# A Mamba block with a feed-forward layer: gate order, transposes and the normalisation of spilled rows rearranged

### What is the reference?

```python
# per core: x is [2048, 4096] f32
proj = x @ in_proj_w.T                      # gate 4096 | hbc 6144 | dt 64
xBC  = silu(conv4(hbc));  y = ssm_scan(xBC, softplus(dt + bias), A_log) + D * x_part
yn   = y * rsqrt(mean_per_group(y*y) + eps) * norm_weight * silu(gate)
x1   = layernorm(x + yn @ out_proj_w.T)     # first big product after the scan ("mat 0")
top1 = argmax(x1 @ gate_w.T)
ffn  = x1 @ W_up.T + lora_delta(x1, top1)   # second one ("mat 1")
out  = layernorm(x1 + ffn)
```

### What does the change do?

Four things are altered together.

1. The gates of the second tile (32 to 63), half of them taken ahead of group 0's rows and half at group 4, are all taken at group 4; two weight loads are issued after groups 0 and 1, and three others at groups 5 to 7 (they were at 2 to 4).
2. The `gy` steps (transposed loads of `y`) are planned at half the spacing and the second tile's start at +12.2 units (it was +22.7); the `gm` steps have 0.6 units of spacing (it was 0.9). The first scan unit and the first convolution steps are planned 3 units later.
3. The 24 spilled pieces of row blocks 8 to 10 of the last matrix (`late`) leave the common list. They were loaded by SyncE, normalised by ScalarE and stored by ScalarE's queue; GpSimd now does all three for them, one after another, with the same three buffers.
4. For the blocks that stay in SBUF, VectorE has six of eight pieces (it had five) and ScalarE two; the buffers that are used again wait for pairs of stores. `rows_h` (L975) is issued ahead of a row block's statistics on ScalarE.

```diff
-    steps += [(t_gate + 0.1 + 0.7 * ic, 1, ("gy", 0, ic)) for ic in range(0, 32, 2)]
-    steps += [(t_gate + 6.1 + 0.9 * ic, 1, ("gm", ic)) for ic in range(32)]
-    steps += [(t_gate + 22.7 + 0.7 * ic, 1, ("gy", 1, ic)) for ic in range(0, 32, 2)]
+    steps += [(t_gate + 0.1 + 0.35 * ic, 1, ("gy", 0, ic)) for ic in range(0, 32, 2)]
+    steps += [(t_gate + 6.1 + 0.6 * ic, 1, ("gm", ic)) for ic in range(32)]
+    steps += [(t_gate + 12.2 + 0.35 * ic, 1, ("gy", 1, ic)) for ic in range(0, 32, 2)]
...
-    gates_at[0] = list(range(32, 48))
-    gates_at[4] = list(range(48, 64))
+    gates_at[4] = list(range(32, 64))
...
-            w_at[2 + (k - 8) if k < 11 else last_use[NB - 7]].append(k)
+            w_at[5 + (k - 8) if k < 11 else last_use[NB - 7]].append(k)
...
+            if (mat, c // 8) == (1, 1):
+                late += [(mat, c, b) for b in range(8)]
+                continue
...
     def on_vector(b):
-        return b in (0, 2, 4, 6, 7)
+        return b not in (2, 5)
...
         if c >= 12 and b >= 6:
-            e.wait_ge(d_zo[(11, 2 * (c - 12) + b - 6) if c < 15 else (12, b - 6)], 16)
+            e.wait_ge(d_zp[c - 12], 32)
...
-        for k in range(2, 8):
+        for k in range(2, 6):
             load_w(e, k)
...
+            if G < 2:
+                load_w(e, 6 + G)
+            if M1 <= G + 1 < NG:
+                rows_h(G + 1)
             if end_of[mat, c] == G:
...
-            if M1 <= G + 1 < NG:
-                rows_h(G + 1)
...
+        def load_late(j):                      # at the end of GpSimd's program
+            mat, c, b = late[j - NJ]
+            if j < NJ + 3:
+                e.wait_ge(d_lo[j % 3], 16 * lo_count(j - 3))
+            else:
+                e.wait_ge(d_po[j % 3], 16 * ((j - NJ) // 3))
+            g = G_of[mat, b, c]
+            e.wait_ge(d_rs[g % 4], 16 * spills(g % 4, g))
+            e.dma_start(lr[j % 3], rows(z_sp, DM, c * 128, 128, b * 512, 512)).then_inc(d_pl[j % 3], 16)
+
+        load_late(NJ)
+        load_late(NJ + 1)
+        for k, (mat, c, b) in enumerate(late):
+            j = NJ + k
+            if k + 2 < len(late):
+                load_late(j + 2)
+            n = mat * 16 + c
+            e.wait_ge(d_pl[j % 3], 16 * (k // 3 + 1))
+            e.wait_ge(v_nb, n + 1)
+            e.wait_ge(AS.sem, AS.at(n, "rstd"))
+            e.tensor_scalar(lr[j % 3], lr[j % 3], rstd[n], nmr[n], ALU.mult, ALU.add).then_inc(g_o, 1)
+            e.wait_ge(g_o, k + 1)
+            e.dma_start(rows(out_tm, DM, c * 128, 128, b * 512, 512), lr[j % 3]).then_inc(d_po[j % 3], 16)
```

More of the change, by code:

```diff
@@ L286, in build_mamba @@
     d_ht = [sem(f"d_ht{i}") for i in range(2)]
-    d_zo = {key: sem("d_zo%d_%d" % key) for key in [(11, b) for b in range(6)] + [(12, 0), (12, 1)]}
+    d_zp = [sem(f"d_zp{i}") for i in range(4)]
+    d_zo = {(11, b): d_zp[b // 2] for b in range(6)}
+    d_zo.update({(12, b): d_zp[3] for b in range(2)})
     d_end = sem("d_end")
@@ L309, in build_mamba @@
     v_seq = Seq(sem("v_seq"))
-    VS_free = sem("v_ones")
+    g_o = sem("g_o")
+    d_pl = [sem(f"d_pl{i}") for i in range(3)]
+    d_po = [sem(f"d_po{i}") for i in range(3)]
     a_gt, v_gt = sem("a_gt"), sem("v_gt")
@@ L375, in build_mamba @@
     t_first = 4.0 * (hbc_done[0] + 1)
-    t_unit = [t_first + 14 + (4.0 * NM - t_first - 66) / NU * u for u in range(NU)]
+    t_unit = [t_first + 17 + (4.0 * NM - t_first - 69) / NU * u for u in range(NU)]
     steps = []
@@ L391, in build_mamba @@
     steps += [(t_tab + 24, 1, ("tab", 0)), (t_first + 1, 1, ("hb", 0)), (t_first + 1.1, 1, ("hb", 1))]
-    steps += [(t_first + 6 + k, 1, ("conv", k)) for k in range(6)]
-    steps += [(t_first + 7.3 + k, 1, ("tr", k)) for k in range(5)]
+    steps += [(t_first + 9 + k, 1, ("conv", k)) for k in range(6)]
+    steps += [(t_first + 10.3 + k, 1, ("tr", k)) for k in range(5)]
     steps += [(t_tab - 2, 1, ("mvz",)), (t_tab + 23.5, 1, ("mvw",)), (t_tab + 26.5, 1, ("mv", 0)), (t_tab + 26.6, 1, ("mv", 1))]
@@ L476, in build_mamba @@
     now_at = {G: [] for G in range(NG)}
-    loaded = []
+    loaded, late = [], []
     G, room = 0, 0.0
@@ L489, in build_mamba @@
                 loaded.append((mat, c, b))
-                room += 0.8 if (mat, c // 8) != (1, 1) else 0.4
+                room += 0.8
                 if room >= 1.0:
@@ L494, in build_mamba @@
     NJ0 = 128
+    NJ = len(loaded)
     done_at = {j: G for G in jobs_at for j in jobs_at[G]}
@@ L716, in sync_prog @@
         for i in range(3):
-            e.wait_ge(d_lo[i], 16 * sum(j % 3 == i for j in range(NJ0, len(loaded))))
-        for key in d_zo:
-            e.wait_ge(d_zo[key], 16)
+            e.wait_ge(d_lo[i], 16 * sum(j % 3 == i for j in range(NJ0, NJ)))
+            e.wait_ge(d_po[i], 16 * (len(late) // 3))
+        for s in range(4):
+            e.wait_ge(d_zp[s], 32)
         e.wait_ge(d_end, 16 * (5 * 8 - len(d_zo)))
```

### Where does the old version spend its time?

How to read it: one execution, slowest core, us unless ns; L and a number is a source line. 1 busy time by engine, 2 the same in 40 slices (tenths; PEclk the granted TensorE clock), 3 DMA queues, 4 the chain that set the end, 5 groups by cost and what they waited for, 6 DMA issues and landing times.

```text
span 4306.8 us, 67454 instructions; the slowest of 8 cores (4289.6 to 4306.8 us)
## 1 busy us (share of the span) xinstructions
PE 4203.0 (98%) x21312; PEld 1941.8 (45%) x21312; DVE 1885.8 (44%) x3278; ACT 1450.7 (34%) x2483; POOL 965.3 (22%) x1179
## 2 busy tenths in 40 slices
PE   6999999999999999999999799999999999999996
PEld 3444444444444444444444344444444444444443
DVE  0256666666666666666663243322212211221122
ACT  0035555555555555555553021111110222122213
POOL 1024444444444444444444100000000000000000
PEclk9999999999999999999999999999999999999998
DMA  9767777767777686777745876768785888567757
GB/s 164 162 110 128 120 123 122 124 121 125 122 125 123 119 129 117 126 126 117 126 93 114 202 210 187 203 193 225 213 215 171 218 211 217 161 222 220 225 175 230
DMA packets 546966, 692.67 MB, mean 161 GB/s; under 512 B 269432, under 2 KB 388856, under 8 KB 519992
## 3 DMA queue, kind: packets, MB, share of 16 engines
q1 hardware_dynamic: 442344, 292.57, 29.3%
q0 software_dynamic: 39904, 177.91, 28.7%
q10 hardware_dynamic: 64368, 217.87, 14.9%
HBM read 646.35 MB, written 223.87 MB: 202 GB/s over the span
## 4 chain that ended last, share of the span: by engine, by line
PE 94%; DMA 3%; SPq 1%; ACT 1%; DVE 0%; issue 0%; POOL 0%; ACTq 0%; another core or an unknown queue 0%; DVEq 0%; POOLq 0%
PE PS L745 50%; PE PS L842 39%; PE PS L790 1%; DMA AR<-xt 1%; SPq L548 1%; PE PS L804 1%; PE PS L811 1%; PE PS L798 1%; DMA out_tm<-AR 1%; PE PS L833 1%; DMA AR<-z_sp 1%; PE PS L755 0%; PE PS L866 0%; DMA AR<-wu_bf 0%; DMA hbc_sp<-AR 0%
## 5 line engine op out<-in xcount | busy, mean ns | idle before, releaser
L745 PE MATMUL PS<-AR 128*128 128x512 bf16 x10240 | 2256.1, 379 | 24.2 <-DMA AR<-xt 22.6
L842 PE MATMUL PS<-AR 128*128 128x512 bf16 x8192 | 1795.2, 380 | 30.6 <-DVE AR L1192 29.1
L745 PEld LDWEIGHTS PS<-AR 128*128 128x128 bf16 x10240 | 1001.7, 98 | 1218.2 <-issue 29.8
L842 PEld LDWEIGHTS PS<-AR 128*128 128x128 bf16 x8192 | 802.2, 98 | 1000.5 <-issue 44.2
L1192 DVE TENSOR_TENSOR AR<-PS,AR 128x512 f32<-128x512 f32 x256 | 177.0, 691 | 1276.3 <-PE PS L842 1236.6
L1112 DVE SCALAR_TENSOR_TENSOR AR<-AR 128x256 f32<-128x256 bf16 x1152 | 578.2, 510 | 172.2 <-ACT AR L888 88.9
L1050 DVE CAST AR<-PS 128x512 bf16<-128x512 f32 x320 | 219.5, 686 | 354.6 <-PE PS L745 354.0
L1345 POOL TENSOR_TENSOR AR<-AR 128x512 f32<-128x512 f32 x128 | 161.7, 1263 | 928.2 <-DVE AR L1155 928.2
L1368 POOL DMA_DIRECT2D AR<-loraB_st x16 | 7.9, 492 | 1593.7 <-PE PS L842 1593.7
L1127 DVE TENSOR_SCALAR AR<-PS 128x512 f32<-128x512 f32 x256 | 164.9, 686 | 305.0 <-PE PS L790 305.0
L975 ACT ACTIVATE AR<-AR 128x512 f32<-128x512 f32 x128 | 104.0, 814 | 541.6 <-DVE AR L1192 472.2
(11 more groups left out here) (98 smaller groups left out, 1968.6 us busy)
## 6 DMA issues: line engine op xcount, KB each, us to landing
AR<-win_t POOLq DMA_DIRECT2D x160, 512.0 KB, 8.3
AR<-wo_bf ACTq DMA_DIRECT2D x64, 1024.0 KB, 7.2
AR<-r_sp SPq DMA_DIRECT2D x256, 256.0 KB, 4.8
AR<-wu_bf ACTq DMA_DIRECT2D x64, 1024.0 KB, 7.0
wo_bf<-wout_t POOLq DMA_DIRECT2D x64, 512.0 KB, 9.2
wu_bf<-wup_t POOLq DMA_DIRECT2D x64, 512.0 KB, 9.2
AR<-xn SPq DMA_DIRECT2D x128, 256.0 KB, 4.5
r_sp<-AR ACTq DMA_DIRECT2D x128, 256.0 KB, 2.9
```

The costliest lines, as they stand in the source:

```text
L745: mm = e.matmul(ps[0:128, 0:TT], wcols(i, dc), xsl(it, dc), start=(dc == 0), stop=(dc == 31))
L842: mm = e.matmul(ps[0:128, 0:512], ych(c, dc), w[:, k * 512:(k + 1) * 512], start=(dc == 0 and mat == 0), stop=(dc == 31))
```

### What were the times without the change?

| what | value |
|---|---|
| median of the runs | 4308.05 us (lowest 4306.22) |
| the profiled execution's own time | 4308.4 us |
| its span, slowest core (5) | 4306.8 us |
| spans of the eight cores | 4289.6 to 4306.8 us |
| PE / DVE / ACT / POOL busy | 4203.0 / 1885.8 / 1450.7 / 965.3 us |
| chain that ended last, PE's share | 94% |

### What happened to the run time?

Run time went up by 0.71%.

The kernel takes 4342.11 us (median) against 4309.47 us before: ratio 1.0071, 95% interval 1.0051 to 1.0091. That is 33 us slower, under 1%. The profiled execution took 4343.7 us.

What follows compares the result with a forecast made beforehand. TensorE was taken to bound nearly the whole span, so only its stalls and the tail could give time. 27 us won at the gates less 16 given back by GpSimd's chain, 11 us net, gave 4297 us, 8 in 10 between 4268 and 4325.

Steps and rivals of the forecast that it cites:

- TensorE's stall of 29 us came from VectorE's order, and would go: Groups 0 to 7: with all 32 gates at group 4, VectorE frees the banks at once; 27 us counted of 29.07.
- If transposes and gate loads land in time: Condition on the gate gain at groups 0 to 7: then nearly the whole stall goes, 27 us, TensorE ending at 4245 us.
- A turn of GpSimd at 5.6 us, ending 51 us behind TensorE: Tail: 24 pieces with a store's flight in every turn, 134 us, ending about 4296 us; the old tail was 35 us.
- 0.4 us counted for semaphores: Tail: part of GpSimd's 5.6 us turn, beside load issue 0.5, arithmetic 1.26, store issue 0.5 and flight 2.9 us.
- The way to a slower kernel: Tail: stores fly 4.5 us beside the kept blocks' bursts, a turn is 7.2 us, kernel about 4335 us; no chance of its own.
- Less work on ScalarE and SyncE: Tail: both lose the spilled pieces and the blocks kept in SBUF finish earlier, but they no longer set the end.

### Why was the prediction wrong?

The forecast was 4297 us with a range to 4325; measured were 4342.1 us. The main cause of the slowdown is the new end: GpSimd takes its 24 spilled pieces one after another with the flight of a store inside every turn. With that part alone added to the kernel before, the time rose from about 4305 us to 4332.1 us. The other parts did not pay for it, since their gain did not reach the slowest core: with the end put back and the rest of the change kept, the kernel took 4308.0 us, as before.

- **That TensorE's stall of 29 us came from VectorE's order, and would go.** Right in the mechanism. The forecast was that VectorE, held by sixteen gates ahead of group 0's rows, kept the PSUM banks, and that gates at group 4 would free them. On the best core (4) groups 0 to 7 ran 60.44 us without a break and TensorE ended 26 us earlier; 27 us were counted. That is the upper end: four other cores without a long wait for weights (1, 2, 3, 7) ended 10 to 22 us earlier. Their stall had been 21 to 26 us, and part of it came back at group 8, where the gates pace the matmuls and the granted clock was 0.66 to 0.83 between 2480 and 2500 us.
- **"If transposes and gate loads land in time", all cores gain 27 us.** This is the larger miss. The condition was stated and not priced. With transposed loads planned at half the spacing, six cores issued the last one between 2414.6 and 2421.4 us, where it had been 2448 to 2456 us on all eight. On cores 0 and 5 it came only at 2455.3 and 2452.4 us: their last loads meet the 1 MB weight loads and hold SyncE's queue, on core 5 for 43 us where core 4 has 12; the residual rows behind them and a weight load that ScalarE now issues behind group 0 come late, and TensorE waits 28.9 us for weights on core 5. Its matmuls of the big products also took 8.7 us more than before (1803.9 against 1795.2 us), at a lower granted clock around the waits, a term that the sum did not have. It ended at 4281.6 us on the slowest core where 4245 us had been forecast: 37 of the 45 us between forecast and measurement. The metric is the slowest core, and with eight cores one nearly always falls behind. Two runs show what it takes: with the old spacing of the transposed loads no core fell far behind (4324 and 4328 us in two executions), and with weight loads held until the transposed loads had landed none did either (4316.9 us).
- **A turn of GpSimd at 5.6 us, ending 51 us behind TensorE.** The mechanism was right and the sum too small. TensorE's end was followed by 60.5 us. The arithmetic took 0.77 us and not the 1.26 us of the two-input add it was priced by. But from the issue of a store to the next load's issue it took 4.3 us in the mean (0.60 us of issue and 76.8/21 = 3.7 us of waiting), where 0.5 + 2.9 us had been counted by the median of the residual stores, and 0.57 us passed between the arithmetic and its store. A turn with such a wait, 21 of the 24, was 6.2 us, and from the first scaled piece to the end GpSimd took 142.6 us (4342.1 - 4199.5), not 134 us. That is 9 us more. The 0.4 us counted for semaphores was an assumption; the 0.57 us in front of the store alone is more. The Trainium skill's page "DMA: Bandwidth & Descriptors", section "Anatomy of one DMA — SWDGE (gpsimd) path", gives about 2.0 us plus bytes over 436 GB/s for a transfer from GpSimd, by which 256 KB would be 2.6 us as an estimate. The quickest stores of this chain, 2.37 us, lie near that; the slowest, 6.80 us, does not.
- **The way to a slower kernel**, stores that fly 4.5 us beside the bursts and 4335 us in all, named the right wait but not the larger cost: the stores came 5.87 us apart and not 7.2 us, and the rest of the way to 4342 us came from the core that fell behind.
- **Less work on ScalarE and SyncE.** It gave nothing at the end, since GpSimd's chain outlasts the kept blocks. With the next load issued behind a piece's arithmetic and store, everything else the same, stores were 4.25 us apart instead of 5.87 us, the end came 23.6 us behind TensorE, and the kernel took 4300.0 us. In this order GpSimd's chain is no loss against the old end: the kernel ended 20.4 to 27.2 us behind TensorE on the eight cores, and 28.2 to 35.7 us in the kernel before. In the whole time a gain is not shown, since 4300.0 us against the 4308.0 us with the old end lies within the spread of the runs.

With the end put back and the weight loads held, the kernel took 4287.7 us, 0.4% under the kernel before (about 4305 us beside it): the gates' new place and the closer spacing are worth some 17 us when the two kinds of load are kept apart. GpSimd's chain in the better order together with the weight loads held was not run. What picks the core that falls behind stays open. In the kernel before, the slowest transposed load took 22.2 to 25.1 us to land on every core, so the meeting itself is not new; that the wait for VectorE hid it there was not tested. Why the closer spacing makes it better on most cores and worse on single ones was not tried further.

### What carries over to other kernels?

In a loop with a few buffers on one in-order queue, ask for each wait what stands behind it: a wait for the last store placed ahead of the arithmetic puts the whole flight into every turn, and the same call a few lines later hides it. Price the flight from the stretch in which the loop will run, not from the median. When the slowest of several cores is the metric, a gain that depends on transfers landing in time is worth only what the unluckiest core gets; keep large loads from meeting the transfers that the queue behind them waits for.

### What did the runs show of the hardware?

How the last transposed loads and the weight loads of 1 MB share the DMA engines differs from core to core. In the same 48 us (2408 to 2456) of the changed kernel, queues on core 5 and then on core 4 (packets, MB, share of 16 engines' time):

```profile
q1 hardware_dynamic: 6391, 1.69, 75.4%
q10 hardware_dynamic: 864, 6.29, 44.7%
```
```profile
q10 hardware_dynamic: 1088, 7.21, 42.5%
q1 hardware_dynamic: 9773, 3.65, 38.5%
```

q1 is SyncE's queue, with the transposed loads; q10 is ScalarE's, with the weights. A packet of q1 held an engine for 0.754 x 16 x 48 us / 6391 = 91 ns on core 5 and 30 ns on core 4, and the core moved less in all: 167 GB/s against 314 GB/s. With the weight loads held back, no core fell that far behind in six executions. The Trainium skill's page "DMA: Bandwidth & Descriptors", section "Issuing engines are not separate DMA queues", says that transfers started by different engines run on the same 16 DMA engines and interleave; these runs agree, since the last four transposed loads from SyncE's queue took 11 to 43 us beside weight loads from ScalarE's queue and 5.3 to 5.8 us without them.
